# Sinkhorn rounds of the last six token tiles: from two chains of three tiles to chains of four and two, with the tail's mixing shared out anew

## The chip, the cores and the metric

The kernel runs on one core of a Trainium2 chip. That core has TensorE (PE, matrix products), VectorE (DVE), ScalarE (ACT), GpSimd (POOL) and SyncE (SP, which issues most DMAs); each works through its own instructions in order, and engines wait for each other on semaphores. The metric is the device time of one execution in microseconds, the median of several runs.

## The reference, cut to what matters

2048 tokens of 512 values (64 sequences of 32). First a layer of a linear map with per-sequence low-rank additions and a dequantized linear map (layer 0), then, in layer 1, a gated feed-forward block with low-rank additions, whose output y goes through a block of four streams of 128 values:

```python
x_norm = y * rsqrt(mean(y * y) + RMS_EPS)                # per token
H_res  = sinkhorn_log((x_norm @ W_res.T).reshape(4, 4) + H_res_base)   # 50 iterations, tau 0.1
H_pre  = softmax(x_norm @ W_pre.T + H_pre_base)          # 4 values per token
H_post = softmax(x_norm @ W_post.T + H_post_base)        # 4 values per token
H_res  = (1 - g) * I + g * H_res                         # g = sigmoid(gate)
x_pre   = einsum('tnc,tn->tc', streams, H_pre)
x_mixed = einsum('tij,tjc->tic', H_res, streams)
out     = x + x_mixed + (x_pre @ W_branch)[:, None] * H_post[:, :, None]
```

The Sinkhorn iterations scale the rows of each token's 4x4 matrix to sum one, then its columns, 50 times over.

## The kernel before

Tokens stand on the 128 partitions, 16 tiles (`NT`) of 128 tokens. Layer 0 comes first and is not touched. Layer 1 runs in eight steps (`N1`) of 256 tokens, two tiles each. A step has eleven slices f of the hidden width: TensorE makes gate and up products, ScalarE `sil`, VectorE `prod`, ScalarE and GpSimd split it into two f16 parts (`acts`). Then comes the down part: `down` on TensorE, first the products of the step's first tile, then a low-rank product that VectorE and ScalarE turn into `td_f` and `td_s`, then the second tile's products, with transposes of `td_s` in the middle of them (`p_at`), then a last product with `bd`, and ScalarE takes `y` and its sum of squares out of PSUM.

The streams of a step's tokens are treated during the next step: `y_transposes` (TensorE), `y_transposed` (ScalarE copies `yT`), `project` (TensorE, into `p_m2`), `mean_square`, `root` and `logits` (VectorE and ScalarE, which make `rstd`, `lg`, and the first rows-and-columns iteration of `hr`), then `xpre` and the branch product, and `base_of`, which writes `base_sb`, all of the output but the mixing. For the last step's tiles 14 and 15 this is done behind the loop.

The other 49 iterations run on VectorE on `hr`, 16 numbers per token and tile, by scaling rows and columns in turn: a half-round is a sum (`sums`), a reciprocal (`inv`) and a product (`hr`), each of which waits for the one before. Tiles are cut into groups (`GROUPS`), each group before into two chains of half its tiles, whose instructions alternate. `advance(groups, k, beside)` issues k half-rounds of the chains of the groups named, with one instruction of `beside` after each, and waits for all of them at its end. Tiles 0 to 3 are done in steps 2 to 4, tiles 4 to 9 in steps 5 to 7, by the tables `CHAIN_F` (half-rounds after each `prod`) and `CHAIN_DOWN` (before and after `td_s`). The last six tiles are started behind the loop, after the last `logits`: 98 half-rounds of two chains of three tiles, 60 of which have the instructions of `xpre` beside them as long as these last, then `base_of`, then the rest.

Mixing: once a group's rounds are done, `gated` makes `hg`. For ten tiles of the earlier groups and three of the last, ScalarE multiplies streams by entries of `hg` (`terms`), TensorE adds them up (`mix`, with the identity as the stationary matrix), and ScalarE copies the sums out (`sums_out`). VectorE mixes the last three tiles itself (`mixing`, 16 instructions a tile). SP stores each tile (`tail_store`).

Of the kernel before, what the change touches and what calls it, by code (L numbers as in the profile page):

```python
# [28 lines left out]
N1 = TOK // C1  # L29
T1 = C1 // P  # L30
# [13 lines left out]
ROUNDS = 50  # L44
# [5 lines left out]
GROUPS = ((0, 4), (4, 10), (10, 16))  # L50
# [4 lines left out]
EARLY = GROUPS[-1][0]  # L55
DIRECT = NT - 2 * T1
ACT_LATE = 3
TERMS = 4
# [18 lines left out]
def build(nc, a, out):  # L77
    ctx = ExitStack()
    with ctx:
# [711 lines left out]
        with ExitStack() as sems1:  # L791
# [13 lines left out]
            round_step = [sem(f"round_step{h}") for h in range(2 * len(GROUPS))]  # L805
# [24 lines left out]
            kept = [*range(EARLY + ACT_LATE)]  # L830
# [17 lines left out]
            def _(sp):  # L848
# [60 lines left out]
                for t in kept[:EARLY]:  # L909
                    tail_store(t, mix_sb, t + 1)  # L910
                for n in range(NT - EARLY):
                    if EARLY + ACT_LATE + n < NT:
                        tail_store(EARLY + ACT_LATE + n, mixed, n + 1)
                    if n < ACT_LATE:
                        tail_store(EARLY + n, mix_sb, EARLY + n + 1)
# [46 lines left out]
            def _(act):  # L962
# [37 lines left out]
                def y_transposed(n):  # L1000

                    act.wait_ge(yt_ps, n + 1)
                    wait(act, lg_ps, n)
                    for t, p in enumerate((p_m1, p_a)):
                        nc.scalar.copy(yT[:, t].rearrange("p k n -> p (k n)"), p[:]).then_inc(yt_sb, 1)  # L1005
# [91 lines left out]
                with act.Fori(1, N1 // 2) as s:  # L1097
                    step(2 * s, 0)
                    step(2 * s + 1, 1)
                act.preload_act_table_set("natural_log_exp_and_others")  # L1100
                root(N1 - 1)
                y_transposed(N1 - 1)
                exps(N1 - 1)

                def terms(t):
                    act.wait_ge(hg_up, group_of[t] + 1)
                    act.wait_ge(tail_in[group_of[t]], loaded[group_of[t]])
                    for k in range(4):
                        slot = (t * 4 + k) % TERMS
                        wait(act, term_used, t * 4 + k + 1 - TERMS)  # L1110
# [6 lines left out]
                def sums_out(t):  # L1117
                    act.wait_ge(term_used, 4 * (t + 1))
                    nc.scalar.copy(tail_mix(t), p_y[:, t % 2, :]).then_inc(mix_sb, 1)

                for t in kept:
                    terms(t)
                    if t not in (0, EARLY):
                        sums_out(t - 1)
                    if t == 2:
                        x_pre_out(N1 - 1)
                    if t == 3:
                        y_out(N1 - 1)
                    if t in (EARLY - 1, kept[-1]):
                        sums_out(t)  # L1130

            @block.vector
            def _(dve):
# [34 lines left out]
                def logits(m, par):  # L1168
# [5 lines left out]
                    link(nc.vector.tensor_tensor(rstd[:], rs0[:], rs1[:], ALU.mult))  # L1174
                    dve.wait_ge(lg_ps, m + 1)
# [54 lines left out]
                halves = [half for a, e in GROUPS for half in ((a, (a + e) // 2), ((a + e) // 2, e))]  # L1230
# [4 lines left out]
                def advance(groups, k, beside=()):  # L1235

                    which = [h for g in groups for h in (2 * g, 2 * g + 1) if issued[h] < whole]
                    for _ in range(min(3 * k, whole - min((issued[h] for h in which), default=whole))):
# [71 lines left out]
                def step(n):  # L1310
                    par = n % 2
                    restart()
                    for f in range(FT):
# [61 lines left out]
                logits(N1 - 1, 1)  # L1375

                last = len(GROUPS) - 1
                advance((last,), TAIL_BESIDE, pre_streams(N1 - 1, 1))
                base_of(N1 - 1)
                advance((last,), 2 * ROUNDS)  # L1380
                gated(GROUPS[last])
                dve.wait_ge(tail_in[last], loaded[last])
                finish(mixing(range(EARLY + ACT_LATE, NT), in_tail))

            @block.tensor
            def _(pe):
# [51 lines left out]
                def y_transposes(m, par):  # L1438
                    pe.wait_ge(y_up, 2 * T1 * (m + 1))
                    wait(pe, base_up, m)  # L1440
                    for t, p in enumerate((p_m1, p_a)):
                        for i in range(KT):
                            mm = nc.tensor.transpose(p[:, i * P:(i + 1) * P], y1[:, par, t, i * P:(i + 1) * P],
                                                     ident32[:])
                    mm.then_inc(yt_ps, 1)
# [115 lines left out]
                def mix(t):  # L1561
                    wait(pe, mix_sb, t - 1)
                    pe.wait_ge(tail_in[group_of[t]], loaded[group_of[t]])
                    nc.tensor.matmul(p_y[:, t % 2, :], ident32[:], tail_mix(t), start=True, stop=False)  # L1564
                    for k in range(4):
                        pe.wait_ge(term_up, t * 4 + k + 1)
                        mm = nc.tensor.matmul(p_y[:, t % 2, :], ident32[:], term[:, (t * 4 + k) % TERMS, :],  # L1567
# [3 lines left out]
                for t in kept:  # L1571
                    mix(t)
                    if t == 1:
                        pre_transposes(N1 - 1)
                    if t == 2:
                        branch_product(N1 - 1)
                    if t == 3:
# [60 lines left out]
```

## Time and profile before

| | us |
|---|---|
| median of 3 runs (721.61 to 727.52) | 722.38 |
| the profiled execution | 725.42 |
| its span, first to last instruction | 723.8 |
| VectorE busy in the span | 469.6 (65%) |
| TensorE busy in the span | 615.2 (85%) |
| ScalarE busy | 291.9 (40%) |
| GpSimd busy | 182.4 (25%) |

The shares are averages over stages: TensorE works through most of the eight steps, which end at about 611.7 us in the profile, and VectorE through the 112 us behind them. On the profile's page an instruction group is named by its source line, engine, operation and tiles; `out<-in`.

### The profile page before, as it was taken

What the parts mean: (1) busy time and instruction counts of PE and PEld (TensorE: products, weight loads), DVE (VectorE), ACT (ScalarE), POOL (GpSimd) and SP (SyncE); (2) the same over time, 40 slices, a digit from 0 to 9 for tenths busy, and PEclk for the clock granted to TensorE, in tenths of its full rate; (3) what the DMA queues carried; (4) which work ended last, traced back from release to release, by engine and by line L of the source; (5) the groups of instructions that cost most, each with busy time, mean ns of one, the idle gap of its engine ahead of it and who ended that gap; (6) DMA issues with size and microseconds to landing.
All of it is one profiled execution on the core that took longest, in us unless ns stands there. A gap on an engine that the chain in (4) does not pass through costs nothing. (4 is left out here: it accounts for less than half of the span.)

```text
span 723.8 us, 17172 instructions
## 1 busy us (share of the span) xinstructions
PE 615.2 (85%) x5346; PEld 432.4 (60%) x5346; DVE 469.6 (65%) x2325; ACT 291.9 (40%) x675; POOL 182.4 (25%) x219
## 2 busy tenths in 40 slices
PE   6993485718999999999998999998999998799408
PEld 2452143316968968968966977975986984443103
DVE  4843646203322432885884885896698699699996
ACT  2524545204325314414423324422432433699307
POOL 6436858710310410410410410310320320000000
PEclk9997697957999999999999999999999999699858
DMA  8698775562452263253253245245226263311102
GB/s 279 246 302 280 233 254 171 123 171 48 139 138 73 61 158 96 61 153 101 62 145 110 56 113 141 54 116 144 55 68 172 52 201 119 122 59 46 44 0 87
DMA packets 76260, 91.43 MB, mean 126 GB/s; under 512 B 46796, under 2 KB 54092, under 8 KB 76180
## 3 DMA queue, kind: packets, MB, share of 16 engines
q1 hardware_dynamic: 69332, 76.13, 37.0%
q0 software_dynamic: 3584, 9.02, 4.0%
q10 hardware_dynamic: 3264, 5.24, 2.4%
q8 instruction: 46, 0.75, 0.4%
q14 instruction: 34, 0.28, 0.1%
HBM read 72.47 MB, written 17.89 MB: 125 GB/s over the span
## 5 line engine op out<-in xcount | busy, mean ns | idle before, releaser
L944 POOL TENSOR_TENSOR acts<-prod,acts 128x256 f16<-128x256 f32 (+1 forms) x88 | 60.7, 693 | 355.9 <-ACT acts L998 355.8
L1484 PE MATMUL p_y<-wd,acts 128*128 128x512 f16 (+1 forms) x528 | 119.1, 379 | 0.0
L1226 DVE TENSOR_TENSOR hr<-hr,inv 128x48 f32<-128x48 f32 (+1 forms) x588 | 108.9, 225 | 0.0
L1424 PE MATMUL p_gu<-xs,wg 128*128 128x256 f16 (+1 forms) x768 | 96.8, 277 | 5.3 <-issue 5.3
L1225 DVE RECIPROCAL inv<-sums 128x12 f32<-128x12 f32 (+1 forms) x588 | 98.2, 209 | 0.0
L1223 DVE TENSOR_REDUCE sums<-hr 128x12 f32<-128x48 f32 (+1 forms) x588 | 97.3, 206 | 0.6
L1424 PE MATMUL p_gu<-xs,wu 128*128 128x256 f16 (+1 forms) x768 | 95.7, 275 | 0.0
L1317 DVE SCALAR_TENSOR_TENSOR prod<-p_gu,sil 128x256 f32<-128x256 f32 x64 | 27.2, 425 | 95.9 <-ACT sil L1043 92.3
L1424 PEld LDWEIGHTS p_gu<-xs,wg 128*128 128x128 f16 (+1 forms) x768 | 75.0, 102 | 15.4 <-issue 6.9
L1484 PEld LDWEIGHTS p_y<-wd,acts 128*128 128x128 f16 (+1 forms) x528 | 50.3, 98 | 55.2
L1567 PE MATMUL p_y<-term,ident 128*128 128x512 f32 x104 | 56.3, 661 | 31.5 <-ACT term L1112 31.0
L1424 PEld LDWEIGHTS p_gu<-xs,wu 128*128 128x128 f16 (+1 forms) x768 | 72.7, 102 | 7.0
L1112 ACT ACTIVATE term<-xT,hg 128x128 f32<-128x128 f32 x192 | 57.3, 405 | 27.5 <-DVE hg L1281 27.5
L1567 PEld LDWEIGHTS p_y<-term,ident 128*128 128x128 f32 x104 | 19.5, 206 | 67.3 <-ACT term L1112 56.8
L1043 ACT ACTIVATE sil<-p_gu 128x256 f32<-128x256 f32 x64 | 24.6, 385 | 82.4 <-PE p_gu L1431 82.2
L998 ACT CAST acts<-prod 128x256 f16<-128x256 f32 (+1 forms) x88 | 35.1, 399 | 31.8 <-DVE prod L1317 31.7
L709 PE MATMUL p_o<-xs,g 128*128 128x512 f16 x192 | 46.9, 399 | 0.0
L412 POOL DMA_INDIRECT b0g<-b_tab,pair_row x32 | 41.5, 1298 | 12.8 <-issue 7.0
L1431 PE MATMUL p_gu<-ta_t,bg 128*128 128x64 f16 (+1 forms) x512 | 36.8, 195 | 0.0
L1431 PEld LDWEIGHTS p_gu<-ta_t,bg 128*128 128x128 f16 (+1 forms) x512 | 33.8, 102 | 2.7
L1424 PE MATMUL p_y<-xs,wu 128*128 128x256 f16 x288 | 35.4, 273 | 0.0
L1424 PE MATMUL p_y<-xs,wg 128*128 128x256 f16 x288 | 35.3, 272 | 0.0
(172 smaller groups left out, 876.4 us busy)
## 6 DMA issues: line engine op xcount, KB each, us to landing
bg<-b_tab SPq DMA_DIRECT2D x60, 344.0 KB, 4.8
ad<-a_tab SPq DMA_DIRECT2D x64, 88.0 KB, 2.4
ag<-a_tab SPq DMA_DIRECT2D x68, 64.0 KB, 2.3
xT<-in_xT SPq DMA_DIRECT2D x4, 1024.0 KB, 10.7
bd<-b_tab SPq DMA_DIRECT2D x64, 64.0 KB, 2.3
base_tok<-base_sb SPq DMA_DIRECT2D x14, 256.0 KB, 4.6
stage<-in_b1t SPq DMA_DIRECT2D x4, 816.0 KB, 9.3
b_tab<-tab_out SPq DMA_DIRECT2D x8, 408.0 KB, 4.1
```

The lines of the kernel that those rows point to most:

```text
L412: pool.indirect_dma_start(out=b0g[:, c % 2, g, :], out_offset=None, in_=b0_tab.rearrange("s r h n -> (s r h) n"), in_offset=bass.IndirectO ...
L709: mm = nc.tensor.matmul(ring(2 * KT + c * KT + o), g16[:, sw, i, o * P:(o + 1) * P], xs[:, c % 2, sx, i, :], start=(n == 0 and i == 0), st ...
L944: pool.tensor_tensor(acts[0:m, 1, f, :], prod[0:m, (par * FT + f) % 2, :], acts[0:m, 0, f, :], ALU.subtract).then_inc(act_lo, 1)
L998: nc.scalar.copy(acts[0:m, 0, f, :], prod[0:m, (par * FT + f) % 2, :]).then_inc(act_hi, 1)
L1112: last = nc.scalar.activation(term[:, slot, i * P:(i + 1) * P], tail_y(t)[:, k * P:(k + 1) * P], ACT.Identity, scale=hg[:, t, 4 * i + k:4 ...
L1223: yield nc.vector.tensor_reduce(sums[:, tiles], h if rows else h.rearrange("p t i j -> p t j i"), AX.X, ALU.add)
L1225: yield nc.vector.reciprocal(inv[:, tiles], sums[:, tiles])
L1226: yield nc.vector.tensor_tensor(h, h, inv[:, tiles].unsqueeze(3 if rows else 2).broadcast_to(shape), ALU.mult)
L1424: nc.tensor.matmul(slot[0:m, tab, :], w[:, sw, i, f * P:f * P + m], xs1[:, par, sx, i, :], start=(k == 0 and i == 0), stop=(k == 2 and i = ...
L1431: mm = nc.tensor.matmul(slot[0:m, tab, at:at + PAIR], bg[:, 2 * t + g, col:col + m], ta_t[:, par, 2 * t + tab, (1 - g) * PAIR:(2 - g) * PAIR],
L1484: nc.tensor.matmul(p_y[:, t, :], acts[0:m, sx, i, t * P:(t + 1) * P], wd[0:m, sw, i, :], start=(i == 0 and k == 0), stop=False)
L1567: mm = nc.tensor.matmul(p_y[:, t % 2, :], ident32[:], term[:, (t * 4 + k) % TERMS, :], start=False, stop=(k == 3))
```

## The change

The last six tiles become two groups of one chain each: tiles 10 to 13 and tiles 14, 15. Tiles 10 to 13 have their logits by f = 1 of the last step, so their chain takes part in ten half-rounds of that step, beside the two chains of tiles 4 to 9 (`JOIN_F` for f = 4 to 10, `JOIN_DOWN` three before `base_of`), and in two more inside the last `logits` (`JOIN_LOGITS`). Behind the loop both chains advance together until that of tiles 10 to 13 is done; its `hg` is made, and tiles 14 and 15 go on alone with VectorE's mixing of tile 12 beside them. ScalarE and TensorE then mix tiles 10, 11 and 14 (before 10, 11, 12), VectorE 12, 13 and 15 (before 13, 14, 15). The number of half-rounds of each tile stays.

The logits are handled by tile: the transposes of a tile wait for that tile's `y` alone, each `yT` copy for its own tile's transposes, each tile's projection for its own copy. Behind the loop ScalarE does the copies ahead of the table load and the root.

```diff
-GROUPS = ((0, 4), (4, 10), (10, 16))
+GROUPS = ((0, 4), (4, 10), (10, 14), (14, 16))
+HALVED = 2
...
-EARLY = GROUPS[-1][0]
+JOIN_F = (0, 0, 0, 0, 1, 1, 1, 1, 1, 1, 1)
+JOIN_DOWN = 3
+JOIN_LOGITS = 2
+EARLY = GROUPS[-2][0]
...
-ACT_LATE = 3
+ACT_TILES = (*range(EARLY), 10, 11, 14)
+DVE_BESIDE, DVE_TILES = (12,), (13, 15)
...
-                for t in kept[:EARLY]:
-                    tail_store(t, mix_sb, t + 1)
-                for n in range(NT - EARLY):
-                    if EARLY + ACT_LATE + n < NT:
-                        tail_store(EARLY + ACT_LATE + n, mixed, n + 1)
-                    if n < ACT_LATE:
-                        tail_store(EARLY + n, mix_sb, EARLY + n + 1)
+                for n, t in enumerate(ACT_TILES):
+                    tail_store(t, mix_sb, n + 1)
+                    if n >= EARLY:
+                        tail_store((DVE_BESIDE + DVE_TILES)[n - EARLY], mixed, n - EARLY + 1)
...
-                    act.wait_ge(yt_ps, n + 1)
                     wait(act, lg_ps, n)
                     for t, p in enumerate((p_m1, p_a)):
+                        act.wait_ge(yt_ps, n * T1 + t + 1)
...
+                y_transposed(N1 - 1)
                 act.preload_act_table_set("natural_log_exp_and_others")
                 root(N1 - 1)
-                y_transposed(N1 - 1)
                 exps(N1 - 1)
...
+                    if meanwhile:
+                        meanwhile()
                     dve.wait_ge(lg_ps, m + 1)
...
-                halves = [half for a, e in GROUPS for half in ((a, (a + e) // 2), ((a + e) // 2, e))]
+                halves = [half for a, e in GROUPS[:HALVED] for half in ((a, (a + e) // 2), ((a + e) // 2, e))]
+                chains_of = [(2 * g, 2 * g + 1) for g in range(HALVED)]
+                for g in range(HALVED, len(GROUPS)):
+                    chains_of.append((len(halves),))
+                    halves.append(GROUPS[g])
...
                             if n in steps and (f >= 2 or n > steps[0]):
-                                advance((g,), CHAIN_F[g][f])
+                                join = JOIN_F[f] if n == N1 - 1 else 0
+                                advance((g, HALVED), join)
+                                advance((g,), CHAIN_F[g][f] - join)
...
-                            advance((g,), CHAIN_DOWN[g][0])
+                            join = JOIN_DOWN if n == N1 - 1 else 0
+                            advance((g, HALVED), join)
+                            advance((g,), CHAIN_DOWN[g][0] - join)
...
-                logits(N1 - 1, 1)
-
-                last = len(GROUPS) - 1
-                advance((last,), TAIL_BESIDE, pre_streams(N1 - 1, 1))
+                logits(N1 - 1, 1, lambda: advance((HALVED,), JOIN_LOGITS))
+
+                advance((HALVED, HALVED + 1), TAIL_BESIDE, pre_streams(N1 - 1, 1))
                 base_of(N1 - 1)
-                advance((last,), 2 * ROUNDS)
-                gated(GROUPS[last])
-                dve.wait_ge(tail_in[last], loaded[last])
-                finish(mixing(range(EARLY + ACT_LATE, NT), in_tail))
+                advance((HALVED, HALVED + 1), 2 * ROUNDS)
+                gated(GROUPS[HALVED])
+                dve.wait_ge(tail_in[HALVED], loaded[HALVED])
+                advance((HALVED + 1,), 2 * ROUNDS, mixing(DVE_BESIDE, in_tail))
+                gated(GROUPS[HALVED + 1])
+                finish(mixing(DVE_TILES, in_tail))
...
-                    pe.wait_ge(y_up, 2 * T1 * (m + 1))
                     wait(pe, base_up, m)
                     for t, p in enumerate((p_m1, p_a)):
+                        pe.wait_ge(y_up, 2 * (T1 * m + t) + 1)
...
-                    pe.wait_ge(yt_sb, 2 * m + 2)
                     for t in range(T1):
+                        pe.wait_ge(yt_sb, T1 * m + t + 1)
```

VectorE in the last step, after the `prod` of f = 4, before (two chains of three tiles, 48 numbers each):

```order
L1317 SCALAR_TENSOR_TENSOR prod<-p_gu,sil 128x256
L1223 TENSOR_REDUCE sums<-hr 128x12 x2
L1225 RECIPROCAL inv<-sums 128x12 x2
L1226 TENSOR_TENSOR hr<-hr,inv 128x48 x2
L1223 TENSOR_REDUCE sums<-hr 128x12 x2
L1225 RECIPROCAL inv<-sums 128x12 x2
L1226 TENSOR_TENSOR hr<-hr,inv 128x48 x2
L1317 SCALAR_TENSOR_TENSOR prod<-p_y,sil 128x256
```

and the same place now:

```order
L1324 SCALAR_TENSOR_TENSOR prod<-p_gu,sil 128x256
L1226 TENSOR_REDUCE sums<-hr 128x12 x2
L1226 TENSOR_REDUCE sums<-hr 128x16
L1228 RECIPROCAL inv<-sums 128x12 x2
L1228 RECIPROCAL inv<-sums 128x16
L1229 TENSOR_TENSOR hr<-hr,inv 128x48 x2
L1229 TENSOR_TENSOR hr<-hr,inv 128x64
L1226 TENSOR_REDUCE sums<-hr 128x12 x2
L1228 RECIPROCAL inv<-sums 128x12 x2
L1229 TENSOR_TENSOR hr<-hr,inv 128x48 x2
L1324 SCALAR_TENSOR_TENSOR prod<-p_y,sil 128x256
```

The first of the two half-rounds has the chain of four tiles as a third member.

VectorE at the end of the rounds, before:

```order
L1223 TENSOR_REDUCE sums<-hr 128x12 x2
L1225 RECIPROCAL inv<-sums 128x12 x2
L1226 TENSOR_TENSOR hr<-hr,inv 128x48 x2
L1281 SCALAR_TENSOR_TENSOR hg<-hr,gsig,eye 128x96
L1294 SCALAR_TENSOR_TENSOR wu<-y,hg,wu 128x128 x16
L1294 SCALAR_TENSOR_TENSOR base_sb<-y,hg,base_sb 128x128 x32
```

and now, the place where the larger chain is done (`wu` is tile 12's output):

```order
L1226 TENSOR_REDUCE sums<-hr 128x16
L1226 TENSOR_REDUCE sums<-hr 128x8
L1228 RECIPROCAL inv<-sums 128x16
L1228 RECIPROCAL inv<-sums 128x8
L1229 TENSOR_TENSOR hr<-hr,inv 128x64
L1229 TENSOR_TENSOR hr<-hr,inv 128x32
L1288 SCALAR_TENSOR_TENSOR hg<-hr,gsig,eye 128x64
L1226 TENSOR_REDUCE sums<-hr 128x8
L1301 SCALAR_TENSOR_TENSOR wu<-y,hg,wu 128x128
L1228 RECIPROCAL inv<-sums 128x8
L1301 SCALAR_TENSOR_TENSOR wu<-y,hg,wu 128x128
L1229 TENSOR_TENSOR hr<-hr,inv 128x32
```

The chain of two tiles runs on with 16 mixing instructions between its own, and 32 more follow its `hg`.

ScalarE behind the loop, before (`ssq` is the sum of squares that `ms` is made of):

```order
L1086 ACTIVATE sq_junk,ssq<-p_y 128x512
L1097 REGISTER_ALU
L1097 COMPARE_AND_BRANCH
L1100 ACT_TABLE_LOAD
L1010 ACTIVATE lnms<-ms 128x2
L1012 ACTIVATE rs<-lnms 128x2
L1005 COPY yT<-p_m 128x512
L1005 COPY yT<-p_a 128x512
```

and now:

```order
L1087 ACTIVATE sq_junk,ssq<-p_y 128x512
L1098 REGISTER_ALU
L1098 COMPARE_AND_BRANCH
L1006 COPY yT<-p_m 128x512
L1006 COPY yT<-p_a 128x512
L1102 ACT_TABLE_LOAD
L1011 ACTIVATE lnms<-ms 128x2
L1013 ACTIVATE rs<-lnms 128x2
```

The two copies stand ahead of the table load and of what waits for `ms`.

## Rows read from the trace of the kernel before

**Rows 1.** Chain of waits, its end: start us, us, engine, tile and line.

```profile
704.16 0.33 DVE hg L1281
...
720.80 0.59 ACT wu L1119
```

**Rows 2.** Busy time by stretch: from:to, length, engines (instructions), granted clock, DMA.

```profile
575.00:595.00 20.00, 20.00 (x218) 17.72 (x216) 19.01 (x87) 6.11 (x16) 6.96 (x8) 1.00 0.51 149
...
675.00:704.00 29.00, 2.22 (x5) 0.68 (x4) 29.00 (x228) 1.28 (x3) 0.00 (x0) 0.59 0.05 19
```

**Rows 3.** Timeline, last step, VectorE's product beside GpSimd: start, length, engine, line.

```profile
582.18 0.79 DVE L1226 TENSOR_TENSOR hr<-hr,inv 128x48 f32<-128x48 f32 x2
582.22 0.68 POOL L944 TENSOR_TENSOR acts<-prod,acts 128x256 f16<-128x256 f32 x1 [1.85 <-ACT acts L998]
```

**Rows 4.** Timeline from the last `td_s` to the last `lg`; in brackets idle time before.

```profile
607.69 0.73 DVE L1350 TENSOR_TENSOR td_s<-td_f,td_s 128x128 f16<-128x128 f32 x2 [0.83 <-ACT td_s L1076]
...
608.48 0.40 PE L1517 MATMUL p_at<-ident,td_s 128*128 128x128 f16 x4 [0.25 <-DVE td_s L1350]
...
611.43 0.60 ACT L1085 ACTIVATE y<-p_y 128x512 f32<-128x512 f32 x1 [1.93 <-PE p_y L1525]
...
613.69 1.28 ACT L1100 ACT_TABLE_LOAD   x1
...
615.78 0.17 DVE L1211 TENSOR_SCALAR ms<-ssq 128x2 f32<-128x2 f32 x1
...
616.33 0.57 ACT L1005 COPY yT<-p_m 128x512 f32<-128x512 f32 x1
616.45 0.17 DVE L1170 TENSOR_SCALAR rs<-rs 128x2 f32<-128x2 f32 x1 [0.50 <-ACT rs L1012]
...
616.79 0.59 ACT L1005 COPY yT<-p_a 128x512 f32<-128x512 f32 x1
...
617.25 0.16 DVE L1174 TENSOR_TENSOR rstd<-rs 128x2 f32<-128x2 f32 x1
...
621.15 0.39 DVE L1177 SCALAR_TENSOR_TENSOR lg<-p_m,rstd,base 128x24 f32<-128x24 f32 x2 [3.74 <-PE p_m L1451]
```

**Rows 5.** Timeline of VectorE in the tail: two half-rounds apart, two chains of three tiles.

```profile
640.30 0.32 DVE L1223 TENSOR_REDUCE sums<-hr 128x12 f32<-128x48 f32 x2
...
641.83 0.32 DVE L1223 TENSOR_REDUCE sums<-hr 128x12 f32<-128x48 f32 x2
```

**Rows 6.** The same for two chains of two tiles, end of step 4.

```profile
438.89 0.30 DVE L1223 TENSOR_REDUCE sums<-hr 128x8 f32<-128x32 f32 x2
...
440.28 0.30 DVE L1223 TENSOR_REDUCE sums<-hr 128x8 f32<-128x32 f32 x2
```

**Rows 7.** Timeline of VectorE: one unrelated instruction between two pairs, start of the tail.

```profile
626.41 0.34 DVE L1257 SCALAR_TENSOR_TENSOR xpre<-y,hpp,xpre 128x128 f32<-128x128 f32 x1
...
626.67 0.31 DVE L1225 RECIPROCAL inv<-sums 128x12 f32<-128x12 f32 x2
```

**Rows 8.** Timeline of VectorE: dependent instructions alone, on two tiles, end of `logits`.

```profile
624.15 0.21 DVE L1204 TENSOR_REDUCE csums<-ex 128x8 f32<-128x32 f32 x1 [0.29 <-ACT ex L1025]
624.39 0.20 DVE L1205 RECIPROCAL cinv<-csums 128x8 f32<-128x8 f32 x1
```

**Rows 9.** Timeline of VectorE at the end: mixing of two tiles.

```profile
709.10 9.23 DVE L1294 SCALAR_TENSOR_TENSOR base_sb<-y,hg,base_sb 128x128 f32<-128x128 f32 x32
```

**Rows 10.** Busy time by stretch, between steps 5 and 6: TensorE first, granted clock third from last.

```profile
497.00:500.00 3.00, 0.85 (x5) 0.28 (x3) 2.35 (x19) 2.24 (x6) 0.00 (x0) 0.93 0.01 3
500.00:503.00 3.00, 3.00 (x19) 2.18 (x17) 0.00 (x0) 0.00 (x0) 0.00 (x0) 0.50 0.49 180
```

**Rows 11.** Timeline of ScalarE in the last step: table load and logarithm.

```profile
563.68 1.28 ACT L1051 ACT_TABLE_LOAD   x1
564.98 0.20 ACT L1010 ACTIVATE lnms<-ms 128x2 f32<-128x2 f32 x1
```

More of the change, by code:

```diff
@@ L804, in build @@
             to_act, from_act, chain = (sem(n) for n in "to_act from_act chain".split())
-            round_step = [sem(f"round_step{h}") for h in range(2 * len(GROUPS))]
+            round_step = [sem(f"round_step{h}") for h in range(HALVED + len(GROUPS))]
             xp_up, xp_ps, xp_sb, yb_ps, yb_sb = (sem(n) for n in "xp_up xp_ps xp_sb yb_ps yb_sb".split())
@@ L826, in rows_of @@
                 return P if f < FT - 1 else FL
-            kept = [*range(EARLY + ACT_LATE)]
             group_of = [g for g, (first, end) in enumerate(GROUPS) for _ in range(first, end)]
@@ L1099, in _, with terms @@
                     step(2 * s + 1, 1)
+                y_transposed(N1 - 1)
                 act.preload_act_table_set("natural_log_exp_and_others")
                 root(N1 - 1)
-                y_transposed(N1 - 1)
                 exps(N1 - 1)
-                def terms(t):
+                def terms(n, t):
                     act.wait_ge(hg_up, group_of[t] + 1)
-                    act.wait_ge(tail_in[group_of[t]], loaded[group_of[t]])
+                    wait(act, tail_in[group_of[t]], loaded[group_of[t]])
                     for k in range(4):
-                        slot = (t * 4 + k) % TERMS
-                        wait(act, term_used, t * 4 + k + 1 - TERMS)
+                        slot = (n * 4 + k) % TERMS
+                        wait(act, term_used, n * 4 + k + 1 - TERMS)
                         for i in range(4):
@@ L1115, in terms, with sums_out @@
                         last.then_inc(term_up, 1)
[L1117 to L1125, printed above, removed]
+                def sums_out(n):
+                    act.wait_ge(term_used, 4 * (n + 1))
+                    nc.scalar.copy(tail_mix(ACT_TILES[n]), p_y[:, n % 2, :]).then_inc(mix_sb, 1)
+                for n, t in enumerate(ACT_TILES):
+                    terms(n, t)
+                    if n not in (0, EARLY):
+                        sums_out(n - 1)
+                    if n == 2:
                         x_pre_out(N1 - 1)
-                    if t == 3:
+                    if n == 3:
                         y_out(N1 - 1)
-                    if t in (EARLY - 1, kept[-1]):
-                        sums_out(t)
+                    if n in (EARLY - 1, len(ACT_TILES) - 1):
+                        sums_out(n)
             @block.vector
@@ L1166, in low_a, with logits @@
                                                 ALU.subtract).then_inc(ta_lo, 1)
-                def logits(m, par):
+                def logits(m, par, meanwhile=None):
                     link(nc.vector.tensor_scalar(rs1[:], rs0[:], 1.0, None, ALU.mult))
@@ L1235, in advance @@
                 def advance(groups, k, beside=()):
-                    which = [h for g in groups for h in (2 * g, 2 * g + 1) if issued[h] < whole]
-                    for _ in range(min(3 * k, whole - min((issued[h] for h in which), default=whole))):
+                    which = [h for g in groups for h in chains_of[g] if issued[h] < whole]
+                    for _ in range(min(3 * k, whole - max((issued[h] for h in which), default=whole))):
                         for h in which:
@@ L1444, in y_transposes @@
                                                      ident32[:])
-                    mm.then_inc(yt_ps, 1)
+                        mm.then_inc(yt_ps, 1)
                 def project(m):
-                    pe.wait_ge(yt_sb, 2 * m + 2)
                     for t in range(T1):
+                        pe.wait_ge(yt_sb, T1 * m + t + 1)
                         for i in range(KT):
@@ L1559, in _, with mix @@
                 project(N1 - 1)
[L1561 to L1564, printed above, removed]
+                def mix(n, t):
+                    wait(pe, mix_sb, n - 1)
+                    wait(pe, tail_in[group_of[t]], loaded[group_of[t]])
+                    if t >= NT - T1:
+                        pe.wait_ge(base_up, N1)
+                    nc.tensor.matmul(p_y[:, n % 2, :], ident32[:], tail_mix(t), start=True, stop=False)
                     for k in range(4):
-                        pe.wait_ge(term_up, t * 4 + k + 1)
-                        mm = nc.tensor.matmul(p_y[:, t % 2, :], ident32[:], term[:, (t * 4 + k) % TERMS, :],
+                        pe.wait_ge(term_up, n * 4 + k + 1)
+                        mm = nc.tensor.matmul(p_y[:, n % 2, :], ident32[:], term[:, (n * 4 + k) % TERMS, :],
                                               start=False, stop=(k == 3))
                         mm.then_inc(term_used, 1)
-                for t in kept:
-                    mix(t)
-                    if t == 1:
+                for n, t in enumerate(ACT_TILES):
+                    mix(n, t)
+                    if n == 1:
                         pre_transposes(N1 - 1)
-                    if t == 2:
+                    if n == 2:
                         branch_product(N1 - 1)
-                    if t == 3:
+                    if n == 3:
                         x_back(N1 - 1, 0)
```

## Prediction

> **What bounds the kernel now.** I read the end of the chain of waits first. It closes with VectorE finishing `hg`, ScalarE and TensorE mixing three tiles and a last copy out of PSUM [rows 1]; before `hg` the chain is VectorE alone for 29 us. The table by stretch says the same: VectorE is busy 29.00 of 29.00 us between 675 and 704, TensorE 2.22 us [rows 2]. So the tail is the length of a chain of small, dependent VectorE instructions. The last step is nearly as full: 19.01 of 20.00 us [rows 2], with the half-rounds of the earlier group between one `prod` and the next. TensorE has slack against this until the middle of the down projection, where it waits 0.25 us for VectorE's `td_s` [rows 4]. From that place on every microsecond put on VectorE before `td_s` delays the last `y`. After `y`, VectorE is through with its fifth arithmetic step (`rstd`) at 617.4 and idles 3.7 us until the projection has landed and `lg` starts at 621.15 [rows 4].
>
> The sum is made against the profiled execution (span 723.8 us, whole time 725.42, which lies 3 us above the median of 722.38, inside the runs' spread); the difference is then put on the median. A half-round is three instructions in each chain (`sums`, `inv`, `hr`), and 98 of them make a chain.
>
> **Term 1, the rounds of tiles 10 to 13 moved into the last step.** Ten half-rounds are joined as a third chain: one in each of f = 4 to 10, three in the down part, all ahead of `td_s`. They are paid in full on VectorE, because it has nothing to wait for there [rows 2]. No row shows three chains. Two chains of three tiles take 0.767 us a half-round (640.30 to 641.83 is two of them) [rows 5], so one chain's share is 0.38; two chains of two tiles take 0.695 [rows 6], so a tile more in each is worth 0.036 a chain, and a chain of four tiles should cost some 0.42. The other way to price it is the unrelated instruction between pairs: 0.26 us from one `xpre` (128 elements) to the next instruction [rows 7], three of which are 0.78. The lower end is zero, if the third chain fits where the two wait for their own results; a gain has no source, since nothing is taken off VectorE here. I take 0.42, the nearer size: 10 x 0.42 = 4.2. Each call also ends by waiting for its last chain, about 0.1 more, eight times; and about as much is returned in the seven f of the loop, where GpSimd's own instruction (582.22, 0.68 us) already holds `hr` up, a stall of 0.47 us in each that the third chain partly fills [rows 3]. **+4.3 us** on `td_s`, bounds 0 to 7.8. Queued behind it are `base_of`, `td_f` and `td_s`; TensorE waits for the last at transposes in the second tile's products, so its 0.25 us becomes some 4.5 us. Earlier in the step I find no new wait: `prod` of f = 10 comes some 2.5 us later, and TensorE asks for it only after the first tile's products.
>
> **Term 2, from `td_s` to `lg`.** Before: 608.42 to 621.15, 12.7 us [rows 4]. After, three things move. The transposes of y's first tile no longer wait for the last square, the two `yT` copies no longer for the root, and two half-rounds stand on VectorE between `rstd` and `lg`. TensorE's clock matters here. Between two earlier steps TensorE worked 0.85 of 3.00 us, and the stretch behind it has a granted clock of 0.50, that is 1.2 GHz in place of 2.4 [rows 10]. A wait of 4.5 us makes that nearly certain, so I run the thirteen matmuls behind it at half speed: `y` starts 3.0 us after `td_s` before [rows 4]; with some 2.7 us of matmuls in it doubled, 5.7. Then ScalarE's four passes over y, 2.2 (7.9); the two copies, 1.05 (9.0); the table load, now behind them, 1.28 (10.3); logarithm, exponential and hand-over, 0.5 (from the end of `ms` to `rs`); `rs` to the end of `rstd`, 0.96 (11.7) [rows 4]. The two half-rounds run alone: on 32 elements a dependent instruction starts 0.24 after the one it needs [rows 8], on 64 some 0.26, so 6 x 0.26 = 1.6 (13.3). The projection is through earlier: it can start at 8.5 and takes 3.7 (from the second copy's end, 617.4, to `lg` at 621.15 [rows 4]), 12.2. So `lg` comes at 13.3 in place of 12.7: **+0.6 us**. At full clock VectorE sets it: the rest of the earlier group ends, as before, 7.4 after `td_s`; with the table load through at 7.6 the same sum gives 10.6, and the term is -2.1.
>
> A table load is a place where page and trace differ. In the last step a load of 1.28 us from 563.68 is followed by the logarithm at 564.98, with no pause [rows 11]. The Trainium skill (ScalarE: Activation LUTs, What ACT_TABLE_LOAD costs) adds a drain of some 1.38 us to each switch of sets. By the page this term would be 1.4 us longer and the whole 725.7; the row decides, and I leave it out.
>
> **Term 3, the pair in the tail.** Before, 98 half-rounds x 0.767 = 75.2 us, and `xpre` and `base_sb` beside them. After, twelve are done and 86 remain, of a chain of four tiles beside one of two. What one costs is not shown. If the tiles in both together set it, 0.767 [rows 5]; if the larger chain does, what two chains of four would take: 0.767 + 0.072 = 0.84 [rows 5, 6]. I take the middle, 0.80, since rows 5 and 6 do not say which it is: 86 x 0.80 = 68.8. **-6.4 us**, bounds -9.2 and -3.0. `xpre` and `base_sb` stay beside the pair at the old price.
>
> **Term 4, from the pair's end to the span's.** Before, 19.7 us (704.1 to 723.8) [rows 1]. After: the first `hg`, 0.4; then tiles 14 and 15 alone, 36 dependent instructions, 16 of them with one mixing instruction of tile 12 behind. These cost some 0.11 + 0.26 = 0.37 each [rows 7], 5.9; the other 20 cost 0.24 [rows 8], 4.8. Then the second `hg`, 0.4; 32 mixing instructions of tiles 13 and 15, 9.2 [rows 9]; and the store, 2.4 as from 721.4 (720.80 + 0.59) to 723.8 [rows 1]. Sum 23.1, **+3.4 us**, within 0.8 either way. ScalarE and TensorE mix tiles 10 and 11 behind the chain of 14 and 15 (10.7 us, time enough for two tiles), and tile 14 beside VectorE's 9.2 us. Three tiles took them 17 us before [rows 1], now they have 20 and are no longer last. Tile 11's copy stands behind tile 14's terms, and its store and that of 13 behind it on SP's queue, but the store of tile 15 is issued after these in any case.
>
> Without a term: in the seven steps before the last the per-tile waits fall on engines that are not late there, and an extra call of `advance` with nothing to do is a few waits already met.
>
> **Sum.** 4.3 + 0.6 - 6.4 + 3.4 = +1.9 us: 722.4 + 1.9 = **724.3**.
>
> **Rivals.**
> *TensorE's clock stays up* over the wait. Against it speaks that gap, which was shorter [rows 10]; for it, that the half clock came only after the gap, so that it might come too late here to touch the matmuls. Term 2 becomes -2.1: 721.6.
> *The pair costs what it did.* Then 86 x 0.767, term 3 is -9.2 and the time 721.5. For it: 0.767 for twice three tiles may be a sum over instructions. Against: from two tiles to three a pair grew by only 0.072 [rows 5, 6], so little of its slot is elements. The Trainium skill (VectorE: DVE Perf Modes, the section on the TRN2 errata) states the rule: 58 cycles plus one per element for each instruction, by which four and two tiles sum to what twice three do. What that gives is this rival's time; no row here has unequal chains. With both rivals 718.8.
> *The larger chain sets the pair's slot*, at 0.84: each instruction of tiles 14 and 15 waits for one of 10 to 13, term 3 is -3.0 and the time 727.7, **slower than before**. It turns slower at 0.78 a half-round, where term 3 is -8.3. For it: a chain's next instruction starts as soon as its forerunner allows [rows 8], and it is the longer instructions that now stand in every slot. Together with joins at 0.78 it would be 731.
> *The joins cost nothing*, since three chains fill the waits of two; the change of place then does not do what I price. Term 1 is 0, `td_s` is on time, term 2 is -2.1: 717.3. Against it: VectorE shows hardly any idle time there [rows 2].
>
> **How the numbers follow.** The forecast has 0.42, the clock staying up 0.16, the pair as before 0.16, both 0.06, the larger chain 0.12 and free joins 0.08. The range reaches from free joins to a slot of 0.84 with some dearer joins: 717.3 to 729.5. A change of less than 1% (7.2 us) cannot be told from none. Below 715.2 it needs free joins and the old pair at once, 0.06; above 729.6 the larger chain and dear joins, 0.08; within, 0.86.
>
> **What would show it.** Per step in the profile after: half-rounds with three chains near 1.2 us; a wait of TensorE for `td_s` of 4 to 5 us with half clock behind it; `lg` some 5 us later than 621.15; a pair's period of 1.6 us for two half-rounds; the first `hg` near 702.6, the last mixing instruction at about 723; VectorE, not ScalarE, last. I am wrong if `td_s` is not later, or if the pair runs at 0.70 or at 0.90.

## The result and the profile after

The changed kernel takes 726.95 us (median of 14 runs), the kernel before 722.39 in runs beside it: a ratio of 1.0052 (95% interval 1.0028 to 1.0076), so slower by 0.5%, 3.8 us: little, but clear of none by the interval. (The two medians differ by 4.6 us; the runs of either kernel spread over 6 to 7 us, and what follows goes by the ratio.) Forecast were 1.9 us more and 724.3.

The chain of waits of the changed kernel ends on VectorE and no longer on ScalarE as in [rows 1]; start us, us, engine, tile, line:

```profile
722.50 1.06 DVE base_sb L1301 x4
...
726.55 0.53 DVE base_sb L1301 x2
```

These are mixing instructions of tile 15. The span of this profile is 729.5 us against 723.8. To see where the 5.7 us came from I cut both timelines at four instructions that every kernel of this study has: the `prod` of f = 4 in the last step, the end of the last `td_s`, the last `lg`, and the first `hg` behind the loop. The table gives the distances for all kernels; each is a difference of two starts (or ends) in its timeline. They rest on one execution of each kernel, but where kernels share the code of a part, its distances agree within 0.1 us.

| us | to end of `td_s` | to `lg` | to first `hg` | to the end | sum |
|---|---|---|---|---|---|
| before | 29.7 | 12.7 | 83.0 | 19.7 | 145.1 |
| after | 35.1 | 13.2 | 78.4 | 22.6 | 149.2 |
| logits only | 29.7 | 9.0 | 83.1 | 19.2 | 141.0 |
| no joins | 28.7 | 11.2 | 86.6 | 20.8 | 147.2 |
| split three | 34.9 | 12.6 | 73.9 | 23.2 | 144.5 |
| joins behind | 28.7 | 13.2 | 79.2 | 21.9 | 143.0 |
| late transposes | 35.1 | 10.7 | 78.4 | 22.6 | 146.8 |
| chains only | 35.1 | 14.3 | 78.4 | 22.6 | 150.4 |
| joins in one call | 30.9 | 10.7 | 80.0 | 21.2 | 142.8 |
| six behind, split three | 28.7 | 10.7 | 78.4 | 19.9 | 137.7 |
| nine behind | 28.7 | 11.1 | 76.5 | 21.0 | 137.3 |
| three behind | 28.7 | 10.0 | 81.2 | 19.9 | 139.7 |

The changed kernel loses 5.4 us in the first part, 0.4 in the second and 2.9 in the last, and wins 4.7 in the third: +4.1. The other 1.5 us lie ahead of f = 4 (578.76 before, 580.30 after), where the diff does next to nothing: the kernels of this study, with the same early code, reach that `prod` anywhere between 575.1 and 580.7 us. So 4.1 us is the change's own, and the ratio says 3.8.

**First part.** The timeline of the changed kernel behind the `prod` of f = 5 shows the joined half-round, with GpSimd beside it:

```profile
583.69 0.54 DVE L1226 TENSOR_REDUCE sums<-hr 128x12 f32<-128x48 f32 x3
...
584.29 0.67 POOL L945 TENSOR_TENSOR acts<-prod,acts 128x256 f16<-128x256 f32 x1 [2.38 <-ACT acts L999]
584.48 0.80 DVE L1229 TENSOR_TENSOR hr<-hr,inv 128x48 f32<-128x48 f32 x3
585.48 0.31 DVE L1226 TENSOR_REDUCE sums<-hr 128x12 f32<-128x48 f32 x2 [0.20 <-DVE hr L1229]
```

583.69 to 585.48 is 1.79 us for the joined half-round, against 1.27 for that of two chains at the same place before (581.62 to 582.89). GpSimd holds one of the products as in [rows 3], and 0.20 us pass idle at the end, where `advance` waits for its last chain. At f = 10 the joined half-round also meets a second instruction of GpSimd, and its first product is held through both:

```profile
600.92 0.67 POOL L945 TENSOR_TENSOR acts<-prod,acts 96x256 f16<-96x256 f32 x1 [3.50 <-ACT acts L999]
601.07 1.56 DVE L1229 TENSOR_TENSOR hr<-hr,inv 128x48 f32<-128x48 f32 x1
601.53 1.03 POOL L937 COPY xc<-xT 128x1024 f32<-128x1024 f32 x1
```

**Second part.** The timeline from `td_s` to `lg`, as in [rows 4]:

```profile
614.67 0.73 DVE L1361 TENSOR_TENSOR td_s<-td_f,td_s 128x128 f16<-128x128 f32 x2 [0.82 <-ACT td_s L1077]
...
615.46 0.61 PE L1529 MATMUL p_at<-ident,td_s 128*128 128x128 f16 x4 [5.70 <-DVE td_s L1361]
...
615.86 4.05 PE L1496 MATMUL p_y<-wd,acts 128*128 128x512 f16 x9
...
620.93 0.60 ACT L1086 ACTIVATE y<-p_y 128x512 f32<-128x512 f32 x1 [4.24 <-PE p_y L1537]
...
624.15 1.28 ACT L1102 ACT_TABLE_LOAD   x1
...
625.92 0.17 DVE L1171 TENSOR_SCALAR rs<-rs 128x2 f32<-128x2 f32 x1 [2.54 <-ACT rs L1013]
...
628.55 0.39 DVE L1180 SCALAR_TENSOR_TENSOR lg<-p_m,rstd,base 128x24 f32<-128x24 f32 x2
```

TensorE waits 5.70 us for `td_s` where it waited 0.25, and its nine products behind the wait take 4.05 us, 0.45 each, where they took 0.23 before. The table by stretch has the granted clock in the third column from the end:

```profile
608.00:616.00 8.00, 2.30 (x14) 1.14 (x12) 7.07 (x45) 0.76 (x2) 0.00 (x0) 0.91 0.18 67
616.00:625.00 9.00, 8.17 (x33) 3.81 (x32) 6.67 (x51) 4.64 (x10) 0.00 (x0) 0.69 0.80 280
```

It falls over the wait; at 0.69 the stretch behind was mostly at 1.2 GHz. `y` comes 5.5 us behind `td_s` in place of 3.0, the table load ends late, and VectorE idles 2.54 us for the root.

**Third part.** Two half-rounds of the pair, `sums` to `sums`, columns as in [rows 5]:

```profile
641.14 0.38 DVE L1226 TENSOR_REDUCE sums<-hr 128x16 f32<-128x64 f32 x2
...
642.79 0.38 DVE L1226 TENSOR_REDUCE sums<-hr 128x16 f32<-128x64 f32 x2
```

1.65 us where [rows 5] have 1.53: a slot, that is one half-round of both chains, of 0.82. The two half-rounds inside the last `logits` show the chain of four tiles alone; they end where `lg` starts, at 628.55:

```profile
626.91 0.22 DVE L1226 TENSOR_REDUCE sums<-hr 128x16 f32<-128x64 f32 x1
```

That is 1.64 us for two, 0.82 each: the pair takes what its larger chain takes alone.

**The end.** The timeline's last stages:

```profile
706.92 0.28 DVE L1288 SCALAR_TENSOR_TENSOR hg<-hr,gsig,eye 128x64 f32<-128x64 f32 x1
...
717.54 0.25 DVE L1288 SCALAR_TENSOR_TENSOR hg<-hr,gsig,eye 128x32 f32<-128x32 f32 x1
...
722.41 4.66 DVE L1301 SCALAR_TENSOR_TENSOR base_sb<-y,hg,base_sb 128x128 f32<-128x128 f32 x16
...
723.83 0.59 ACT L1120 COPY base_sb<-p_y 128x512 f32<-128x512 f32 x1 [0.75 <-PE p_y L1581]
```

Tiles 14 and 15 need 10.6 us alone, and VectorE ends 2.7 us behind ScalarE.

### The profile page after: what moved, and what is told of

Its sections match the earlier page's. It is cut to its first block and busy times, and to the rows that moved or that the text cites. A ratio compares the mean times of both kernels' runs of the same rounds, so it can differ in the third digit from the quotient of the medians.

```text
span 729.5 us, 17312 instructions
## 1 busy us (share of the span) xinstructions
PE 616.0 (84%) x5346; PEld 431.8 (59%) x5346; DVE 473.5 (65%) x2326; ACT 291.9 (40%) x675; POOL 183.6 (25%) x219
## 5 line engine op out<-in xcount | busy, mean ns | idle before, releaser
L1496 PE MATMUL p_y<-wd,acts 128*128 128x512 f16 (+1 forms) x528 | 121.0, 383 | 0.0
L1229 DVE TENSOR_TENSOR hr<-hr,inv 128x32 f32<-128x32 f32 (+2 forms) x588 | 108.0, 223 | 0.3
L1226 DVE TENSOR_REDUCE sums<-hr 128x8 f32<-128x32 f32 (+2 forms) x588 | 97.6, 206 | 3.9 <-DVE hr L1229 3.5
L1228 DVE RECIPROCAL inv<-sums 128x8 f32<-128x8 f32 (+2 forms) x588 | 95.3, 203 | 0.3
L1581 PEld LDWEIGHTS p_y<-term,ident 128*128 128x128 f32 x104 | 19.9, 208 | 64.5 <-ACT term L1113 52.9
L999 ACT CAST acts<-prod 128x256 f16<-128x256 f32 (+1 forms) x88 | 35.1, 399 | 38.6 <-DVE prod L1324 38.6
L417 POOL DMA_INDIRECT b0g<-b_tab,pair_row x32 | 42.3, 1323 | 12.6 <-issue 7.0
L728 PE MATMUL p_o<-t_t,b0g 128*128 128x64 f16 x128 | 6.9, 216 | 34.3 <-DMA b0g<-b_tab,pair_row 34.3
```

What stands on the lines that cost most here:

```text
L417: pool.indirect_dma_start(out=b0g[:, c % 2, g, :], out_offset=None, in_=b0_tab.rearrange("s r h n -> (s r h) n"), in_offset=bass.IndirectO ...
L999: nc.scalar.copy(acts[0:m, 0, f, :], prod[0:m, (par * FT + f) % 2, :]).then_inc(act_hi, 1)
L1226: yield nc.vector.tensor_reduce(sums[:, tiles], h if rows else h.rearrange("p t i j -> p t j i"), AX.X, ALU.add)
L1228: yield nc.vector.reciprocal(inv[:, tiles], sums[:, tiles])
L1229: yield nc.vector.tensor_tensor(h, h, inv[:, tiles].unsqueeze(3 if rows else 2).broadcast_to(shape), ALU.mult)
L1496: nc.tensor.matmul(p_y[:, t, :], acts[0:m, sx, i, t * P:(t + 1) * P], wd[0:m, sw, i, :], start=(i == 0 and k == 0), stop=False)
```

## The experiments

My theory after the result: VectorE sets the time from f = 4 of the last step to the end, so that a half-round moved ahead is paid for there and only its price differs from place to place; the idle wait ahead of `lg` was the one thing to win. Rivals: TensorE's wait and half clock are the cost, and the joins themselves are free; or the pair's slot does not depend on how the tiles are cut.

**Logits by tile alone.** The kernel before with only the waits by tile and ScalarE's order:

```diff
+                y_transposed(N1 - 1)
                 act.preload_act_table_set("natural_log_exp_and_others")
                 root(N1 - 1)
-                y_transposed(N1 - 1)
```

> Before with the logits handled by tile alone (transposes, copies and projection per tile, copies ahead of the table load); chains and mixing as before. My theory (VectorE sets the end from the last step on, and an idle wait of it is what can be won): td_s is on time, lg is no longer held by the projection but comes some 9.6 us behind the end of td_s in place of 12.7, all of the tail moves up with it: 719.3 us, -3.1. Rival (the projection runs at half clock and holds lg as before, or ScalarE's later table load takes the gain): 722.4, no change.

Measured: 720.0 us, ratio 0.9954 (0.993 to 0.9979), 3.3 us faster. `lg` comes 9.0 us behind `td_s`. Timeline:

```profile
604.05 0.73 DVE L1350 TENSOR_TENSOR td_s<-td_f,td_s 128x128 f16<-128x128 f32 x2 [0.83 <-ACT td_s L1076]
...
610.56 1.97 PE L1451 MATMUL p_m<-proj,yT 128*128 128x24 f32 x16 [0.40 <-ACT yT L1005]
...
613.62 0.16 DVE L1174 TENSOR_TENSOR rstd<-rs 128x2 f32<-128x2 f32 x1
...
613.81 0.39 DVE L1177 SCALAR_TENSOR_TENSOR lg<-p_m,rstd,base 128x24 f32<-128x24 f32 x2
```

`lg` follows `rstd` at once, with none of the 3.74 us in [rows 4]. The projection also took 1.97 us in place of 3.61: it now runs before the clock falls (granted clock 1.00 from 610.5 to 612.6 here, 0.50 from 617.4 to 621.2 in the kernel before). This part of the change is worth 3.3 us, and so the rest of it costs 6 to 7.

**No joins in the last step.**

```diff
-JOIN_F = (0, 0, 0, 0, 1, 1, 1, 1, 1, 1, 1)
-JOIN_DOWN = 3
+JOIN_F = (0,) * 11
+JOIN_DOWN = 0
```

with what is left of tile 12's mixing done behind the second `hg`.

> After without the ten half-rounds in the last step; the two inside the logits stay, so that the pair runs 96 half-rounds and tiles 14 and 15 two alone. My theory (every half-round moved ahead costs VectorE some 0.54 us there, late td_s adds little more, and the pair's slot is 0.82 since the larger chain sets it): joins 0, td_s to lg 10.7 (-2.0), pair 96 x 0.82 = 78.7 against 75.2 (+3.5), the end as before since ScalarE's three tiles end last again (0): 723.9 us. Rival B (TensorE's wait for td_s and its half clock are the cost, the pair is worth 0.767): 96 x 0.767 = 73.6, -1.6, and -2.0: 718.8 us.

Measured: 724.21, ratio 1.0005 (0.9984 to 1.0026). The median of before wanders by a few us between the sets of runs, so here and below I put the ratio on 722.4: 722.8, 3.4 us below the changed kernel and 1.1 below my figure. The rival's 718.8 is out: `td_s` is on time, the granted clock is 1.00 from 604 to 614, and the pair still takes 86.6 us to its `hg`, 3.6 more than before, since its slot is longer.

**Three and three tiles.**

```diff
-GROUPS = ((0, 4), (4, 10), (10, 14), (14, 16))
+GROUPS = ((0, 4), (4, 10), (10, 13), (13, 16))
```

and a wait of VectorE for the later group's `base_tok`.

> After with the six tiles cut into three and three (tiles 10 to 12 early, 13 to 15 later) in place of four and two; all else as in after. My theory (the larger chain sets the pair's slot: 0.82 with four tiles, 0.767 with three): the pair 86 x 0.767 = 66.0 against 70.7, the joins 0.04 cheaper each: about 5 us below the changed kernel, 722. Rival (the slot is a sum over the tiles of both chains): no change against the changed kernel, 726.5 to 727.

Measured: 723.02, ratio 0.9985 (0.9961 to 1.0008), so 721.3 by the ratio, 4.8 us below the changed kernel. The third part falls from 78.4 to 73.9 us with the same 86 half-rounds. The timeline, two half-rounds apart:

```profile
640.53 0.32 DVE L1226 TENSOR_REDUCE sums<-hr 128x12 f32<-128x48 f32 x2
...
642.07 0.32 DVE L1226 TENSOR_REDUCE sums<-hr 128x12 f32<-128x48 f32 x2
```

1.54 us against 1.65, the same six tiles in both. So the larger chain sets the slot, and not the sum over both.

**The joins behind `td_s`.** None ahead of it; behind it one call with both chains of the earlier group and the early chain, nine half-rounds:

```diff
+                            if n == N1 - 1:
+                                advance((g, HALVED), 2 * ROUNDS)
```

> After with the joins moved behind td_s: none in f = 4 to 10 and none in the down part ahead of td_s, but nine in the rest of the earlier group's rounds behind it (eleven in all with the two in the logits). td_s is on time and TensorE does not wait there. My theory (the joins cost VectorE the same 0.53 wherever they stand; lateness of td_s and half clock add only what VectorE waits for the root): td_s to lg is 9 x 1.30 + 3.75 = 15.4 (+2.7), pair 87 x 0.82 = 71.3 (-3.9), end +2.2: +1.0, 723.4 us. Rival B (the cost lies in TensorE's wait and half clock, joins themselves fill VectorE's waits): td_s to lg 10.7 (-2.0), with -3.9 and +2.2: -3.7, 718.7 us.

Measured: 721.84, ratio 0.9975 (0.995 to 0.9999), 720.6 by the ratio. It lies between the two: the interval to `lg` is 13.2 us, not 15.4 and not 10.7. The timeline, one half-round of three chains to the next:

```profile
606.89 0.48 DVE L1226 TENSOR_REDUCE sums<-hr 128x12 f32<-128x48 f32 x3
...
607.92 0.48 DVE L1226 TENSOR_REDUCE sums<-hr 128x12 f32<-128x48 f32 x3
```

1.03 us, and 1.04 on average over the nine, some 0.27 above the pair's 0.767. My price of 0.53 was too high for joins that follow each other, and the rival's zero too low.

**Late transposes.** TensorE's last step with `td_s`'s transposes behind all of the second tile's products, the last two steps outside its loop:

```diff
-                        if i == 7:
+                        if i == (FT - 1 if late else 7):
```

> After, with TensorE's transposes of td_s in the last step behind all of the second tile's products in place of their middle, so that nine products no longer stand behind the wait; for this the last two steps stand outside TensorE's loop. My theory (products at half clock behind the wait hold y, y holds the squares, these the table load, and that lg): y starts some 2.3 us behind the end of td_s in place of 5.5, lg comes some 10.7 behind it in place of 13.2, the total falls by 2.5. Rival (VectorE alone holds lg, the half clock costs nothing): lg stays at 13 behind td_s and the total as it was. Unrolling may shift the whole by 2 us either way, so that the two intervals decide and not the total.

Measured: 722.88, ratio 0.999 (0.9961 to 1.0018). The timeline:

```profile
615.11 0.40 PE L1529 MATMUL p_at<-ident,td_s 128*128 128x128 f16 x4 [3.77 <-DVE td_s L1361]
...
617.06 0.60 ACT L1086 ACTIVATE y<-p_y 128x512 f32<-128x512 f32 x1 [0.93 <-PE p_y L1537]
...
623.90 0.16 DVE L1175 TENSOR_TENSOR rstd<-rs 128x2 f32<-128x2 f32 x1
...
625.74 0.39 DVE L1180 SCALAR_TENSOR_TENSOR lg<-p_m,rstd,base 128x24 f32<-128x24 f32 x2
```

`y` 2.0 us behind `td_s` (5.5 in the changed kernel), `lg` 10.7 (13.2), the other three parts as they were. So what stood behind the wait, at half clock, cost 2.5 us. The total fell by 4.5 by the ratios, whose difference is uncertain by 2.7; no more than the 2.5 is shown, and the steps outside the loop were not tried by themselves.

**Chains only.** After with the logits as before (the reverse of the first experiment's edit).

> After with the logits handled as before (all transposes behind the last square, copies behind the root). My theory (logits by tile are worth only 1.2 here against 3.7 us without the joins, since late y and VectorE's joins hold lg then): lg 14.4 behind td_s in place of 13.2, 728. Rival (their gain of 3 to 4 us is in the changed kernel too and hides a chain change that costs 7 to 8): 730 to 731.

Measured: 729.89, ratio 1.0085 (1.0052 to 1.0118), 728.5 by the ratio, at my 728; its interval, 726.2 to 730.9, does not shut out the rival's 730, so the timeline decides:

```profile
626.37 3.61 PE L1463 MATMUL p_m<-proj,yT 128*128 128x24 f32 x16 [1.62 <-ACT yT L1006]
...
630.08 0.39 DVE L1180 SCALAR_TENSOR_TENSOR lg<-p_m,rstd,base 128x24 f32<-128x24 f32 x2 [2.09 <-PE p_m L1463]
```

`lg` is 14.3 us behind `td_s` in place of 13.2. In the changed kernel the logits by tile are worth 1.1 us by the profiles (2.3 by the ratios, whose intervals overlap), in the kernel before 3.7.

**Joins in one call ahead of `td_s`.** Eight in place of seven single ones and three.

```diff
-JOIN_F = (0, 0, 0, 0, 1, 1, 1, 1, 1, 1, 1)
-JOIN_DOWN = 3
+JOIN_F = (0,) * 11
+JOIN_DOWN = 8
```

> After with no joins in f = 4 to 10 and eight in one call ahead of td_s (ten in all with the logits). My theory (a call's end and GpSimd's hold double a third chain's price in the loop): td_s late by 8 x 0.28 + 0.2 = 2.4 in place of 5.4, 724. Rival (a third chain costs 0.54 in any place ahead of td_s): late by 4.3, 726.

Measured: 720.42, ratio 0.9964 (0.9941 to 0.9987), 719.8 by the ratio. `td_s` is late by 2.2 us against the kernel without joins (30.9 against 28.7), 0.28 a half-round. The timeline has the call's first `sums` and TensorE's wait:

```profile
594.58 0.51 DVE L1226 TENSOR_REDUCE sums<-hr 128x12 f32<-128x48 f32 x3
...
607.44 0.40 PE L1529 MATMUL p_at<-ident,td_s 128*128 128x128 f16 x4 [1.53 <-DVE td_s L1361]
```

TensorE waits 1.53 us and `y` comes 3.0 behind `td_s`: no half clock here (granted 1.00 from 607.4 to 613). `lg` comes 10.7 behind `td_s`, as with the late transposes, though the nine products stand behind the wait: it was their clock that cost the 2.5 us, not their place. Both forecasts of the total were too high by 4 to 6 us. Mine counted the time to `td_s` alone; the table has 4.2 us less there than in the changed kernel, 2.5 less to `lg`, 1.4 less at the end and 1.7 more in the third part.

**All together.** Three and three tiles, six joins in one call behind `td_s`, none elsewhere.

```diff
+GROUPS = ((0, 4), (4, 10), (10, 13), (13, 16))
+JOIN_BEHIND = 6
...
+                            if n == N1 - 1:
+                                advance((g, HALVED), JOIN_BEHIND)
```

> After with all that was found put together: three and three tiles, joins only behind td_s and only six, in one call, none in the logits; tiles 13 to 15 then run six half-rounds alone, with tile 12's 16 mixing instructions beside 18. My theory (a third chain costs 0.28 in a call of its own and twice that where each half-round is a call; the larger chain sets the slot; alone is free only beside mixing): td_s on time, lg 10.5 behind it (9.0 with logits by tile alone), the pair 92 x 0.767, first hg 78.5 behind lg (83.0), end 19.4 behind it: some 3 us below logits by tile alone, 717. Rival (moving rounds ahead gains nothing in any place, since what the pair saves comes back at the end): as logits by tile alone, 720, or worse.

Measured: 715.9, ratio 0.9899 (0.9867 to 0.9931), 1% below the kernel before and 1.5% below the changed one. By the ratio that is 715.1, below my 717; the rival's 720 is out. The timeline's marks:

```profile
611.82 0.38 DVE L1226 TENSOR_REDUCE sums<-hr 128x12 f32<-128x48 f32 x2 [0.20 <-DVE hr L1229]
...
616.48 0.39 DVE L1180 SCALAR_TENSOR_TENSOR lg<-p_m,rstd,base 128x24 f32<-128x24 f32 x2
...
694.91 0.27 DVE L1288 SCALAR_TENSOR_TENSOR hg<-hr,gsig,eye 128x48 f32<-128x48 f32 x1
...
701.63 0.27 DVE L1288 SCALAR_TENSOR_TENSOR hg<-hr,gsig,eye 128x48 f32<-128x48 f32 x1
...
711.03 0.59 ACT L1120 COPY base_sb<-p_y 128x512 f32<-128x512 f32 x1 [0.75 <-PE p_y L1584]
```

The first `hg` is 78.4 us behind `lg`, where the logits alone have 83.1; the second follows 6.7 us later. ScalarE ends last.

**Nine and three joins** in that kernel.

```diff
-JOIN_BEHIND = 6
+JOIN_BEHIND = 9
```

> The same as the three-and-three kernel with six joins behind td_s, with nine. My theory (alone is free only beside mixing, and tile 12 has 16 instructions for it): lg 0.8 later, first hg 2.3 earlier behind lg, the end 2.1 later behind that since nine more instructions run alone with nothing beside: +0.6, 716.5 us. Rival (each half-round moved ahead pays for itself): 3 x 0.5 less, 714.4.

> The same with three joins; what is left of tile 12's mixing when the nine instructions alone are done comes behind the second hg. My theory: lg 0.8 earlier, first hg 2.3 later behind it, and the end no sooner than 19.2 behind that, since ScalarE's three tiles end last: +1.0, 717 us. Rival (joins do not matter here, the gain is the logits by tile and the split): 715.9, no change.

Measured: nine 714.91, ratio 0.9873 (0.9843 to 0.9903); three 718.45, ratio 0.9915 (0.9884 to 0.9947). For nine I was wrong in sign: the table has 0.4 us less than six, not 0.6 more. `lg` is only 0.4 later, as the call now runs to the group's end and its 0.20 us of waiting falls away, and the end only 1.1 later, as VectorE had slack behind ScalarE with six. Rows of this kernel's end:

```profile
691.89 0.27 DVE L1288 SCALAR_TENSOR_TENSOR hg<-hr,gsig,eye 128x48 f32<-128x48 f32 x1
...
700.90 0.27 DVE L1288 SCALAR_TENSOR_TENSOR hg<-hr,gsig,eye 128x48 f32<-128x48 f32 x1
...
705.79 4.66 DVE L1301 SCALAR_TENSOR_TENSOR base_sb<-y,hg,base_sb 128x128 f32<-128x128 f32 x16
```

The second `hg` comes 9.0 us behind the first, and VectorE ends last again. With three the table has 2.0 us more than with six, where I had 1.0. The intervals of the three ratios overlap; from three to six the gain is mostly the third part's, from six to nine most of it goes back at the end.

## Why the prediction held, and which terms were off

The sign of the sum, its smallness and the place where it is made came out as forecast; the sum was 2 us short. The stated range, 12 us wide, held the times of nearly all the rivals, so that the time lies in it says little; the terms are the test.

- *Term 1*, +4.3, measured 5.4 (5.44 by the two timelines), after term 3 the most mis-sized. The step that failed is "each call also ends by waiting for its last chain, about 0.1 more", and that GpSimd's hold would return as much. In the loop each joined half-round is a call of its own with 0.20 us idle, and a product is held as before, until GpSimd is through. From one `prod` to the next, f = 4 to 6 take 3.05 us where they took 2.52, so 0.53 for a join, and f = 7 to 9 0.54 to 0.64 more; f = 10 and the down part take 2.1 more for four joins, with the product held 1.56 us among them. The third chain itself was priced too high, 0.42 against 0.27 to 0.28 (joins behind, joins in one call): "one chain's share is 0.38" is not so, since two chains leave room for some of a third's instructions. Both errors partly cancelled. The ten joins cost the changed kernel 6.4 us against the same kernel without them (35.1 against 28.7); eight in one call cost 2.2. No run has single calls away from GpSimd, so the 0.20 us of a call's end is read from the timeline and was not tried by itself.
- *Term 2*, +0.6, measured +0.4. The steps came out one by one: wait 5.7 us, half clock, `y` at 5.5 (forecast 5.7), `lg` at 13.2 (13.3). The late transposes and the joins in one call, both with `lg` at 10.7, show that it was the work at half clock behind the wait, not VectorE, that held `lg`.
- *Term 3*, -6.4, measured -4.7. The step that failed is "I take the middle, 0.80": the slot is 0.82, what the larger chain takes alone. [rows 6] and [rows 8] held this already: three dependent instructions on two tiles alone, 3 x 0.24 = 0.72, take about as long as a pair of such chains, 0.695. So the rival of the larger chain, to which I gave 0.12, was right in kind and nearly in size, and 726.95 lies nearer to its 727.7 than to my 724.3. The split into three and three confirms the mechanism. The rival of the unchanged pair is out: an equal number of elements in the pair did not give an equal slot. By the rule of the Trainium skill (VectorE: DVE Perf Modes, the section on the TRN2 errata), four and two tiles sum to what twice three do. The trace does not agree, with 0.82 against 0.767 us.
- *Term 4*, +3.4, measured +2.9: the chain alone with mixing beside took 10.6 us for 10.7 forecast.
- *The clock staying up* did not happen; *joins for nothing* did not either: each of the first six joins lengthens its f by 0.53 to 0.98 us against the kernel without joins.
- What the forecast did not see: its term 2 held a gain of 3.7 us (logits only) and a loss of 4.1 by the half-rounds moved ahead. The logits alone won 3.3 us by the ratio; with the chains made equal and the joins put behind `td_s` in one call the gain was 7.3.

What stays open: kernels with an empty call of `advance` in the loop reach `td_s` 1.0 us sooner than the kernel before (28.7 against 29.7) with the same arithmetic. The timelines show where, not why. From f = 8 to 9 it is 0.4 us, an idle time ahead of `prod` that is gone. From 9 to 10 it is 0.3, as `ta_s` beside GpSimd is through sooner. Behind that it is 0.2, where a product beside GpSimd takes 0.28 in place of 0.75. Nor was the effect of taking TensorE's last steps out of its loop followed up.

## What to carry to other kernels

Where one engine sets the time over several stages, work moved from a later to an earlier one is not saved but priced anew: compare what it costs beside the chains there (here 0.28 us a half-round in one call, 0.53 and more in single ones beside GpSimd) with what it saves (0.77 to 0.82) and with what its partner then costs alone (0.7, or little if other work stands beside it). Chains that alternate should be of equal size: in each of the sizes run here, a pair took what its larger chain takes alone. And measure the parts of a change apart: here one part was worth 3.3 us by itself, and the whole lost 3.8.

## What the runs showed of the hardware that I had not expected

- Two dependent chains of small instructions that alternate on VectorE take what the larger takes alone: one of 64 numbers a partition takes 0.82 us a half-round alone and with one of 32 beside it. Alone, one of 48 takes 0.77 (the last three half-rounds with nine joins, 698.60 to 700.90) and one of 32 takes 0.695 (the changed kernel, 714.76 to its second `hg`); two of 48 take 0.767, two of 32 0.695.
- Three alternating chains (of 48, 48 and 64 numbers a partition) take 1.03 to 1.05 us a half-round: VectorE accepts a third small instruction for 0.09 us while two chains wait for their own results.
- A product on VectorE (`hr`) that starts while an instruction of GpSimd runs ends only after it, some 0.05 us behind. Of the pair in [rows 3] the first, 0.05 us ahead of GpSimd, takes 0.20 us; the second starts at 582.29 and takes 0.67; in the changed kernel one that starts at 584.48 takes 0.55. `sums` and `inv` in the same places take their usual 0.2.
- A wait of TensorE of 5.70 us was followed by products of 0.45 us each in place of 0.23 (granted clock 0.50 from 616 to 620); one of 3.77 us by a granted clock of 0.50 from 617 to 619 (late transposes); one of 1.53 us by none such.
